# Feed-forward projections of a transformer block as seven products of halves

### Which function is being tuned?

```python
x = x + tanh(g_xattn[0]) * xattn(layernorm(x), ctx, mask, Wq, bq, Wk, bk, Wv, bv, Wo, bo, ...)
x = x + tanh(g_ffn[0]) * ffn(layernorm(x), w_fc, w_proj)

def ternarize_weight(w):
    abs_mean = max(mean(abs(w)), 1e-05)
    thr = 0.7 * abs_mean
    return where(w > thr, 1, where(w < -thr, -1, 0)) * abs_mean

def ffn(x, w_fc, w_proj):                                    # w_fc [2560, 1024], w_proj [1024, 2560]
    h = einsum('bsd,hd->bsh', x, ternarize_weight(w_fc))
    h = square(relu(h))
    return einsum('bsh,dh->bsd', h, ternarize_weight(w_proj))
```

### What was edited?

Both projections are cut in halves in each of their three dimensions, and the eight products of halves become seven (the Winograd form of Strassen's scheme). For the first one, the seven token operands are three halves of a pair of token tiles and four sums or differences of such halves, made by VectorE before the split; the seven weight operands are three ternary quarters and four sums of quarters in fp8, made once by GpSimd. The sums of products that several outputs share are copied from one PSUM bank to another as a starting value (a seed), by ScalarE or VectorE, and the next product adds to it. After relu and square, the hidden quarters are summed and subtracted on VectorE (three quarters and four sums: seven pieces), each of them is split, and seven products of the second projection are scaled and added to the output tile by VectorE. A matmul of the first projection now has 256 columns (two hidden chunks share a bank of 512), one of the second still has 512. The residual input of the second stage is loaded a second time for the output.

```diff
+    PRODUCTS = 7
+    HK = KC // 2
+    GROUPS = HK // 2
+    HD2 = DC // 2
+    HTOK = BT * P // 2
+    QCOLS = DC * HID // 4
...
+            def load_pair(q):
+                j, p = divmod(q, 2)
+                for h in range(2):
+                    sp.dma_start(pair_tiles(q)[h], x1_t[:, j * BT + p + 2 * h, :]).then_inc(pair_loaded[h], 16)
+
+            def turn_x2(q, pieces):
+                j, p = divmod(q, 2)
+                for i in pieces:
+                    if j and p == 0 and i == 0:
+                        sp.wait_ge(fc_mm, j * GROUPS * PRODUCTS)
+                    sp.wait_ge(x2_lo_done, PRODUCTS * q + i + 1)
+                    sp.dma_start_transpose(x2T[i][:, :, p * P:(p + 1) * P], token_halves(q, i)
+                                           ).then_inc(turned_count(q, i)[0], 16)
...
+            def weight_part(n, rows, done):
+
+                m, part = divmod(n, WPARTS)
+                dst, left, right, op, reads = rows[m]
+                cols = slice(part * (QCOLS // WPARTS), (part + 1) * (QCOLS // WPARTS))
+                if reads is not None:
+                    pool.wait_ge(done, reads * WPARTS + part + 1)
+                nc.gpsimd.tensor_tensor(dst[:, cols], left[:, cols], right[:, cols], op, saturate=False).then_inc(done, 1)
+
+
+            fc_rows = ((fc_w[SUM1], fc_w[SUM3], fc_w[6], ALU.add, None), (fc_w[SUM3], fc_w[0], fc_w[SUM3], ALU.subtract, None),
+                       (fc_w[SUM2], fc_w[SUM1], fc_w[0], ALU.subtract, 0), (fc_w[SUM4], fc_w[3], fc_w[SUM2], ALU.subtract, 2))
+
+            proj_rows = ((proj_w[DIF1], proj_w[DIF3], proj_w[0], ALU.subtract, None),
+                         (proj_w[DIF2], proj_w[5], proj_w[DIF1], ALU.subtract, 0),
+                         (proj_w[DIF3], proj_w[5], proj_w[DIF3], ALU.subtract, None),
+                         (proj_w[DIF4], proj_w[3], proj_w[DIF2], ALU.subtract, 1))
...
+            pool.wait_ge(proj_loaded, 16 * WLOADS)
+            for n in range(4 * WPARTS):
+                if n == WPARTS:
+                    pool.wait_ge(x1_done, NT)
+                weight_part(n, proj_rows, proj_summed)
+            for q in range(2, 2 * NBLK):
+                pair_norm(q)
...
+            def pair_scale(q):
+                for h in range(2):
+                    act.wait_ge(shift3_ready, 2 * q + h + 1)
+                    nc.scalar.activation(pair_tiles(q)[h], pair_tiles(q)[h], ACT.Identity, scale=rstd3[h][:, :],
+                                         bias=shift3[h][:, :]).then_inc(x2_scaled, 1)
+
+            def operand_hi(q, pieces):
+                for i in pieces:
+                    n = PRODUCTS * q + i
+                    if i in (DIF1, DIF2, DIF3, DIF4):
+                        act.wait_ge(x2_dif, 4 * q + (DIF1, DIF2, DIF3, DIF4).index(i) + 1)
+                    else:
+                        act.wait_ge(x2_scaled, 2 * q + (2 if i == 5 else 1))
+                    if n >= 4:
+                        act.wait_ge(x2_turned[n % 4], 16 * (n // 4))
+                    nc.scalar.activation(token_halves(q, i)[:, 0:HALF], operand(q, i), ACT.Copy).then_inc(x2_hi_done, 1)
...
+            def piece_hi(n, i):
+                act.wait_ge(h_made[i], n + 1)
+                if n == GROUPS - 1 and i == SUM3:
+                    act.wait_ge(x1_stored, 16 * NT)
+                nc.scalar.activation(hidden(n % GROUPS, i, 0), work[n % 2][PIECE_BUF[i]], ACT.Copy).then_inc(h_hi_done, 1)
+
+            def relu(n, i, ps, buf, done):
+                act.wait_ge(fc_mm, PRODUCTS * n + i + 1)
+                nc.scalar.activation(work[n % 2][buf], bank[ps], ACT.Relu, scale=HS).then_inc(done, 1)
+
+            def square(n, i, buf, done):
+                act.wait_ge(done, n + 1)
+                nc.scalar.activation(work[n % 2][buf], work[n % 2][buf], ACT.Square).then_inc(h_made[i], 1)
+
             for j in range(NBLK):
-                for k in range(KC):
-                    act.wait_ge(fc_mm, j * KC + (k + 1))
-                    nc.scalar.activation(hrelu[k % 2], half(psS, k % 2), ACT.Relu, scale=RS / XS
-                                         ).then_inc(relu_done, 1)
-                    act.wait_ge(relu_done, j * KC + (k + 1))
-                    if k >= 2:
-                        act.wait_ge(h_ready, j * KC + (k - 1))
-                    elif j == 0 and k == 1:
-                        act.wait_ge(p_turned, 32 * NT)
-                    nc.scalar.activation(hsq[k % 2], hrelu[k % 2], ACT.Square).then_inc(square_done, 1)
+                for g in range(GROUPS):
+                    n = j * GROUPS + g
+                    y = bank[FC_Y[g % 2]]
+
+                    act.wait_ge(fc_mm, PRODUCTS * n + 1)
+                    nc.scalar.activation(bank[FC_V], y, ACT.Copy).then_inc(v_seeded, 1)
+                    if g:
+                        piece_hi(n - 1, SUM3)
+                    act.wait_ge(fc_mm, PRODUCTS * n + 2)
+                    if n >= 2:
+                        act.wait_ge(h_lo_done, piece_count(n - 2, SUM1))
+                    nc.scalar.activation(work[n % 2][BUF_Q], bank[FC_Q], ACT.Copy, scale=HS).then_inc(q_copied, 1)
+                    if g:
+                        piece_hi(n - 1, SUM2)
+                        piece_hi(n - 1, 3)
+                        piece_hi(n - 1, SUM4)
+                    if n >= 2:
+                        act.wait_ge(h_lo_done, piece_count(n - 2, 3))
+                    relu(n, 3, FC_V, BUF_V, relu_v)
+                    square(n, 0, BUF_V, relu_v)
+                    piece_hi(n, 0)
+                    act.wait_ge(fc_mm, PRODUCTS * n + 5)
+                    nc.scalar.activation(bank[FC_W], y, ACT.Copy).then_inc(w_seeded, 1)
+                    if n >= 2:
+                        act.wait_ge(h_lo_done, piece_count(n - 2, SUM4))
+                    relu(n, 5, FC_Z, BUF_Z, relu_z)
+                    piece_hi(n, 6)
+                    relu(n, 6, FC_W, BUF_W, relu_w)
+                    square(n, 3, BUF_W, relu_w)
+                    piece_hi(n, SUM1)
+                for i in (SUM3, SUM2, 3, SUM4):
+                    piece_hi(n, i)
                 if j + 1 < NBLK:
-                    for t in range(BT):
-                        x2_hi_part(j + 1, t)
+                    for q in (2 * j + 2, 2 * j + 3):
+                        pair_scale(q)
+                        operand_hi(q, range(PRODUCTS))
...
+            def pair_differences(q, which):
+                if 1 in which:
+                    dve.wait_ge(x2_scaled, 2 * q + 2)
+                    dve.wait_ge(x2_lo_done, PRODUCTS * q)
+                    nc.vector.tensor_tensor(operand(q, DIF1), half(pair_tiles(q)[1], 0), operand(q, 0), ALU.subtract
+                                            ).then_inc(x2_dif, 1)
+                if 2 in which:
+                    dve.wait_ge(x2_dif, 4 * q + 1)
+                    nc.vector.tensor_tensor(operand(q, DIF2), operand(q, 5), operand(q, DIF1), ALU.subtract
+                                            ).then_inc(x2_dif, 1)
+                if 3 in which:
+                    dve.wait_ge(x2_dif, 4 * q + 2)
+                    nc.vector.tensor_tensor(operand(q, DIF3), operand(q, 5), operand(q, DIF3), ALU.subtract
+                                            ).then_inc(x2_dif, 1)
+                if 4 in which:
+                    dve.wait_ge(x2_dif, 4 * q + 2)
+                    dve.wait_ge(x2_lo_done, PRODUCTS * q + DIF1 + 1)
+                    nc.vector.tensor_tensor(operand(q, DIF4), operand(q, 3), operand(q, DIF2), ALU.subtract
+                                            ).then_inc(x2_dif, 1)
+
+            def operand_lo(q, pieces):
+                for i in pieces:
+                    dve.wait_ge(x2_hi_done, PRODUCTS * q + i + 1)
+                    tile = token_halves(q, i)
+                    nc.vector.tensor_tensor(tile[:, HALF:D], operand(q, i), tile[:, 0:HALF], ALU.subtract
+                                            ).then_inc(x2_lo_done, 1)
...
+            def piece_lo(n, i):
+                dve.wait_ge(h_hi_done, piece_count(n, i))
+                hi, lo = (hidden(n % GROUPS, i, part) for part in range(2))
+                nc.vector.tensor_tensor(lo, work[n % 2][PIECE_BUF[i]], hi, ALU.subtract).then_inc(h_lo_done, 1)
+
+            def sum_out(j, p, done, tile, ps, first):
+
+                t, h = tile
+                q = 2 * j + p
+                dst = half(obuf[p + 2 * t], h)
+                dve.wait_ge(proj_mm, PRODUCTS * q + done + 1)
+                if first:
+                    dve.wait_ge(out_loaded[p + 2 * t], 16 * (j + 1))
+                else:
+                    dve.wait_ge(out_added, 8 * q + (1, 3, 5, 2)[2 * t + h])
+                nc.vector.scalar_tensor_tensor(out=dst, in0=bank[OUT_BANKS[p][ps]], scalar=kout, in1=dst,
+                                               op0=ALU.mult, op1=ALU.add).then_inc(out_added, 1)
 
             for j in range(NBLK):
                 more = j + 1 < NBLK
-                for k in range(KC):
```

(238 more changed lines are left out.)

252 lines of the change are left out of this document (147 added, 105 removed).

### What does the profiler show before the change?

The page is one execution under the profiler, slowest core; times in us unless marked ns, Lnnn a source line. Parts: engine busy times, 40 slices in busy tenths (PEclk is TensorE's granted clock), DMA queues, the critical chain, the costliest instruction groups (busy, mean ns, idle before and its releaser), DMA issues.

```text
span 1997.8 us, 22539 instructions
## 1 busy us (share of the span) xinstructions
PE 1933.6 (97%) x9424; PEld 918.7 (46%) x9424; DVE 967.6 (48%) x1411; ACT 545.3 (27%) x739; POOL 148.9 (7%) x170
## 2 busy tenths in 40 slices
PE   6889999999999999899999999999999999999999
PEld 5734454445444544344444444444444444444444
DVE  6876576877787778634323323223233233232220
ACT  6454342233333333113113022032031130230210
POOL 0002111211121111110000000000000000000000
PEclk9899999999999999999999999999999999999999
DMA  9259953774377448931220220211201202202000
GB/s 368 67 149 215 230 144 74 157 193 122 90 176 182 108 107 216 183 81 54 53 74 0 53 74 11 64 53 32 68 28 43 85 0 53 74 11 64 11 11 32
DMA packets 258007, 190.38 MB, mean 95 GB/s; under 512 B 209137, under 2 KB 220529, under 8 KB 257906
## 3 DMA queue, kind: packets, MB, share of 16 engines
q1 hardware_dynamic: 226944, 135.30, 26.8%
q10 hardware_dynamic: 30962, 53.64, 9.8%
HBM read 99.76 MB, written 38.80 MB: 69 GB/s over the span
## 4 chain that ended last, share of the span: by engine, by line
PE 78%; DVE 7%; DMA 7%; issue 3%; ACT 3%; SPq 1%; POOL 1%; ACTq 0%; DVEq 0%; POOLq 0%
PE psS L1139 27%; PE psT L1155 14%; PE psD L1155 14%; PE psS L1058 12%; PE psD L1058 9%; DMA breg<-xn 3%; DMA breg<-in_wffn 2%; PE psT L1041 2%; DVE stats L651 1%; DMA x_scratch<-xreg 1%; DVE breg L878 1%; DVE xreg L754 1%; DVE wreg L714 1%; DMA wreg<-in_bo 1%; DVE rowp L705 1%
## 5 line engine op out<-in xcount | busy, mean ns | idle before, releaser
L1139 PE MATMUL psS<-areg,wreg 128*128 128x512 f16 x2240 | 484.6, 379 | 0.0
L1058 PE MATMUL psS<-areg,breg 128*128 128x512 f16 x1536 | 345.8, 384 | 19.0 <-DMA breg<-xn 18.4
L1139 PEld LDWEIGHTS psS<-areg,wreg 128*128 128x128 fp8e4 x2240 | 219.2, 98 | 264.3
L1058 PE MATMUL psD<-areg,xreg 128*128 128x512 f16 x1488 | 329.7, 379 | 6.8 <-issue 3.4
L1155 PE MATMUL psT<-wreg,areg 128*128 128x512 fp8e4 x1280 | 278.9, 379 | 0.0
L1155 PE MATMUL psD<-wreg,areg 128*128 128x512 fp8e4 x1280 | 278.9, 379 | 0.0
L1058 PEld LDWEIGHTS psS<-areg,breg 128*128 128x128 f16 x1536 | 150.5, 99 | 207.0 <-DMA breg<-xn 24.3
L991 DVE CAST areg<-breg 128x512 f16<-128x512 f32 x160 | 68.3, 427 | 365.9 <-ACT breg L631 365.9
L1058 PEld LDWEIGHTS psD<-areg,xreg 128*128 128x128 f16 x1488 | 144.3, 98 | 180.8 <-issue 7.6
L624 ACT ACTIVATE breg<-psS 128x512 f32<-128x512 f32 x160 | 95.5, 597 | 461.5 <-PE psS L1139 461.5
L1155 PEld LDWEIGHTS psD<-wreg,areg 128*128 128x128 f16 x1280 | 125.3, 98 | 150.9
(11 more groups left out here) (142 smaller groups left out, 1452.6 us busy)
## 6 DMA issues: line engine op xcount, KB each, us to landing
breg<-in_wffn ACTq DMA_DIRECT2D x40, 512.0 KB, 4.4
breg<-in_wffn ACTq DMA_DIRECT2D x80, 256.0 KB, 3.3
xreg<-in_x SPq DMA_DIRECT2D x32, 512.0 KB, 4.2
x_scratch<-xreg SPq DMA_DIRECT2D x32, 512.0 KB, 2.6
out<-breg SPq DMA_DIRECT2D x32, 512.0 KB, 2.6
xreg<-x_scratch SPq DMA_DIRECT2D x28, 512.0 KB, 3.3
ternary_scratch<-breg ACTq DMA_DIRECT2D x80, 64.0 KB, 2.2
wreg<-ternary_scratch ACTq DMA_DIRECT2D x10, 512.0 KB, 4.7
```

What stands on the lines that cost most here:

```text
L1058: last = nc.tensor.matmul(half(ps, h), left[:, cols], half(right[:, c, :], h), start=first, stop=final)
L1139: last = nc.tensor.matmul(half(psS, k % 2), qfc[:, d, k * P:(k + 1) * P], part[:, d, :], start=(d == 0 and part is T_hi), stop=(d == DC - ...
```

### What were the times without the change?

| quantity | value |
|---|---|
| median of 3 runs | 2003.84 us |
| the profiled execution | 1999.59 us |
| its span in the profile | 1997.8 us |
| TensorE matmul busy | 1933.6 us (97%), 9424 matmuls |
| TensorE weight load busy | 918.7 us (46%) |
| VectorE busy | 967.6 us (48%) |
| ScalarE busy | 545.3 us (27%) |
| GpSimd busy | 148.9 us (7%) |
| busy in the 54 us from 904 to 958 us (first projection) | TensorE 54.00, VectorE 18.28, ScalarE 19.19 us |
| busy in the 68 us from 958 to 1026 us (second projection) | TensorE 68.00, VectorE 18.99, ScalarE 4.88 us |

### What happened to the run time?

Faster: a run takes 3.8% less time than it did.

The changed kernel took 1924.78 us (median of 4 runs, 1922.26 to 1928.12) against 2002.84 us before (median of 4 runs, too): a ratio of 0.9617, 95% interval 0.9581 to 0.9654. So it is faster by 3.8%, but some 45 us slower than forecast. The profiled execution spans 1920.5 us.

What follows compares the result with a forecast made beforehand. TensorE alone was taken to set the second stage's pace; seven eighths of the columns remain. 2002 less 132 us of matmul savings plus 8 us of pauses gave 1878, said as 1880 us, range 1862 to 1920 us.

Steps and rivals of the forecast that it cites:

- The second projection saves 40 matmuls of 215.7 ns in a block: Second stage, second projection: 280 instead of 320 matmuls of 512 columns a block, 8.6 us less, 69 us over 8 blocks.
- A matmul of 256 columns takes 109 ns, by a line through those of 128 and of 512: First projection, 560 matmuls of 256 columns: 61.2 instead of 69.0 us a block, 63 us less over 8 blocks.
- The two terms: Second stage on TensorE: 69 us saved in the second projection and 63 us in the first, together 132 us.
- 15 operations on ScalarE and 15 on VectorE in each group fit below 12.2 us: Per group of 112 matmuls (12.2 us): new work needs 9.3 us on ScalarE and 10.4 us on VectorE, so both fit.
- the rival of 2030 us: Seeds' round trip over PSUM, ScalarE, VectorE makes groups 16 us; 40 groups lose 152 us; slower by over 1%: chance 0.04.
- The pauses cost 8 us in all: TensorE pauses at the change from attention to the second stage and at some block ends: 8 us added.
- The change from attention to the second stage, where the sums, the turned operands and the last residual meet, costs a few us: Between the stages, GpSimd's sums, 14 turned operands and the last residual cause pauses, within the 8 us added.

### Why was the prediction right about the gain of the matmuls and wrong about the time?

The forecast was 1880 us (1862 to 1920); the measured 1924.78 us lies above that range. The main cause of the outcome is that TensorE computes seven eighths of the columns: there are more matmuls (11024 in place of 9424), but those of the first projection are half as wide and the second projection has 280 in place of 320 a block. From the second projection of the first block to the end the kernel takes 917.6 us instead of 1040.6, 123.0 us less. The main cause of the miss is that GpSimd's weight sums, which I had taken as free, hold up VectorE and the order of GpSimd: with all sums left out (and products reading plain quarters instead) the kernel took 1870.5 us, 54.3 us less, and attention's last batch and the first block of the second stage were 48.0 us shorter.

Step by step:

- *The second projection saves 40 matmuls of 215.7 ns in a block.* Right: it takes 60.43 us for 280 of them, against 69.0 us for 320.
- *A matmul of 256 columns takes 109 ns, by a line through those of 128 and of 512.* Right: 109.2 ns, 12.23 us for a group of 112. (256 columns lie a third of the way from 128 to 512 and not half way, as the forecast has it; the 109 ns are the value at a third.) The two terms come to 132 us, and the spans of the kernel before and of the one without sums, 1997.8 and 1866.8 us, are 131.0 us apart.
- *15 operations on ScalarE and 15 on VectorE in each group fit below 12.2 us.* Right wherever GpSimd is quiet: from the second block on TensorE waits for no seed. This is also why the rival of 2030 us, that the seeds make every group take 16 us, did not come about. Groups of 22 us did occur, but only beside GpSimd's sums.
- *The pauses cost 8 us in all.* This is the step that failed: the spans are 77.3 us apart where the matmuls alone give 132 us, so about 55 us stood against the gain. I priced VectorE's work at 0.69 us throughout, a duration from a stage in which GpSimd was busy for 18 of 1094 us, with roots of one column, and GpSimd's 64 sums had no price of their own within the 8 us. In the first block GpSimd works for 54.5 us without a break, VectorE's instructions with both inputs in SBUF (13 of the 15 in a group) go from 0.69 to as much as 1.81 us, and a group takes 22 us. With the sums for the second projection alone left out this block fell from 96.6 to 77.6 us and the kernel took 1903.0 us. With the same sums put once more into the fourth block, where nobody waits for them, that block's first projection grew by 22 us and the kernel took 1943.5 us.
- *The change from attention to the second stage, where the sums, the turned operands and the last residual meet, costs a few us.* Wrong in size, as a part of the same 8 us: attention's last batch became 30.3 us longer, of which 29.1 go away with the sums. Two parts are told apart. GpSimd waited 28.3 us for the weights that it was to add, with six sums and the reciprocal root of a tile queued behind, and TensorE stood idle for 12.7 us; with the sums begun one step later, and none left out, the kernel took 1912.4 us and the batch was 9 us shorter. The other 20 us are the sums themselves. How these 20 divide between roots that stand behind sums and VectorE's stretched instructions no run separates; the traces make the two look about equal (11.8 us of idle time in front of the instruction that needs the root, 11.1 us of longer instructions), which is an estimate.

What lengthens VectorE's instructions fits the Trainium skill, page "SBUF — State Buffer", section "SBUF: two separate sides": VectorE and GpSimd share a pair of ports that is locked for a whole instruction, taken by a GpSimd operation or by a VectorE operation that runs in a two-port mode or, against a GpSimd operation that reads SBUF, has two SBUF inputs, and "the other fully blocks". The traces agree on who is hit in the first block: L1210, two inputs in SBUF, goes from 0.69 to 1.81 us; L1238 and L1245, one input in PSUM, stay at 0.68 to 0.69 us in both stretches. In attention an instruction with one SBUF input (L874, 128x1024) was hit too, with a mean of 1.57 us beside the sums and 1.08 us without them; that it runs in a two-port mode no trace shows. They agree less well on the size. A sum of 128x640 takes 1.29 us where it runs undisturbed (three in 3.88 us) and as an estimate 0.69 + 1.29 = 1.98 us would be the period of a pair whose instructions exclude each other for their full length; the pairs follow one another in 1.73 us (eight sums in 13.87 us), so 0.25 us of the two still overlap.

### What carries over to other kernels?

Before work is given to GpSimd because it is idle, look at what VectorE has to do in the same stretch: if its instructions read two operands from SBUF, count each of them at nearly the sum of its own duration and that of a GpSimd instruction (here 1.73 us for 0.69 and 1.29), see whether VectorE still fits (here it needed 10.4 of 12.2 us before and 22 us with it), and put the work where VectorE has room. And don't let an engine that serves small results to others (a reciprocal root for each tile) wait for a long transfer or run a train of long instructions ahead of them. The trade of matmul columns for elementwise work itself held in steady state: with 9.3 us on ScalarE and 10.4 us on VectorE for each 12.2 us of TensorE, and about one product between a seed and its use, TensorE didn't wait for a seed.

### What was not expected of the hardware?

Matmuls of 256 columns, each with its own weight load of 128x128 in fp8, follow one another in 109.2 ns at a granted clock of 1.00: halving the columns cost 1% (2 x 109.2 against 215.8 ns).

Pauses of TensorE cost more than their length: 48 matmuls took 10.52 us as a rule and 12.75 us behind a pause of 12.70 us, 12.31 us behind one of 6.27 us, and still 10.52 us behind ones of 1.83 and 3.71 us. The granted clock shows why: while TensorE stood idle from 784 to 788 us, and for its first matmuls up to 792 us, it was 0.50, the lower of its two levels (1.2 GHz in place of 2.4 GHz); from 792 to 796 us it was 0.94 and from there on 1.00. Behind the 3.71 us it stayed at 1.00. Over the stretch from 905 to 1000 us it was 0.89 in the changed kernel, and 0.97 with all sums left out.
